# Cross-attention with a routed FFN on one core: scores stacked into two matmuls a piece, q's first half projected ahead of the last tile's transposes, layer-norm statistics moved to ScalarE

## The chip, the core and the metric

The kernel runs on one core of one Trainium2 chip. The core has five engines that run in order and wait for each other by semaphores: PE (TensorE matmul; PEld is its weight load), DVE (VectorE), ACT (ScalarE), POOL (GpSimd) and SP (SyncE, which issues transfers). The metric is the device time of one execution in microseconds, lower is better.

## The reference, cut to what matters

`x` is 4 x 1024 rows of 256; the context has 77 keys per batch; there are 16 heads of 16.

```python
def attention(query, ctx, mask):                 # query = layernorm(x)
    q, k, v = query @ Wq.T + bq, ctx @ Wk.T + bk, ctx @ Wv.T + bv   # split in 16 heads
    scores = q @ k.T / sqrt(16);  scores[mask == 0] = -1e9
    return (softmax(scores) @ v).merge_heads() @ Wo.T + bo
x = x + attention(layernorm(x), ctx, mask)
x = x + ffn(layernorm(x))      # top-2 of 8 experts by a softmax gate, plus a shared expert
```

## The kernel before

**Numbers in two parts.** A matmul operand is rounded to a high part (HI) and the rest is kept as a low part (LO). `product` (L1461) makes three matmuls into the same PSUM bank: HI x HI, HI x LO and LO x HI. For an operand that PE itself made, ScalarE writes HI from PSUM (`high`) and VectorE writes LO = PSUM - HI (`low`); the product waits for both.

**Steps.** Stage one is written out as steps s = -1 to 7. A step takes one group of 512 rows (four tiles t = 0..3 of 128) through attention; beside that it finishes the group before (output projection `out_proj`, second layer norm, gate, top-2 routing, scatter of the rows) and begins the next one (first layer norm `ln1`, transposes of the normalised rows `xn`, q projection `q_half`). The order on each engine is the order of the code in that engine's own `step`; nothing reorders it. Step 0 has no group before it and step 7 none after it. Stage two (shared expert, experts by row lists, final sums) starts behind step 7.

**Scores.** `scores(s, t)` (L1500) multiplies q of a tile (stationary, 128 rows of q by 128 tokens) with `kbd`, the keys spread to one block per head, 8 heads in each half c of the 256 q rows. The 1232 columns (16 heads x 77) go to three banks SB[0..2] in pieces of 462, 154 + 308 and 308 columns, three matmuls each: 12 per tile. VectorE's `softmax` takes the maximum per head (`mx`, L1091) and writes the difference (`prob`, L1098); the next tile's scores wait until a bank is read. ScalarE's `exp_tile` (L758) follows, PE transposes the probabilities in three parts (`probs_T`, L1534), ScalarE copies each part out (`probT_tile`, L766), PE multiplies with the values (`probs_V`, L1545), and VectorE divides by the row sums (`norm`, L1115 and L1119). `probs_T` has two banks for three parts, so its third part waits until the first is copied out.

**q.** `q_half(c)` is 6 matmuls of 512 columns into GB[c] (ps6, ps7). ScalarE writes `qT` HI of that half (L890), VectorE `qT` LO (L1265), one instruction of 128 partitions x 512 each. The next step's scores wait for q_lo.

**The handoff from step to step** on VectorE is: q LO, `norm` of tile 3, `softmax` of the next step's tile 0, `low` of the attention output (`attnT`, L1010). Then PE starts `out_proj` (24 matmuls, L1465, after PE's transposes of `attn`). The start of `out_proj` is used below as the mark of a step.

**Layer norm 1.** VectorE's `ln1` computes mean and variance of the next group (BATCH_NORM_STATS2 and AGGREGATE, L994 and L999, two per tile) ahead of `norm` of tile 0; GpSimd makes scale and shift from them (`scale_shift`); ScalarE applies them (`normalise`, L773).

Of the kernel before, what the change touches and what calls it, by code (L numbers as in the profile page):

```python
# [10 lines left out]
ALU = mybir.AluOpType  # L11
# [66 lines left out]
C_END = C_TAILID + 2 * E  # L78
# [16 lines left out]
def xattn_ffn_kernel(nc, x, ctxT, mask, mask_rows, wq, wk, wv, wo, bq, bk, bv, bo, gate, w13, w2, b13, b2,  # L95
# [7 lines left out]
    with ExitStack() as ctx:  # L103
# [43 lines left out]
        kval = sb1("kval", [P, DC, B, SK])  # L147
        kfill = sb1("kfill", [P, DC, B, SK])
# [129 lines left out]
        rowhead = cst[:, C_ROWH:C_ROWH + HH]  # L278
        headmask = cst[:, C_HEADM:C_HEADM + NCH * CH_HEADS]
# [57 lines left out]
        sa_ok, ra_ok, sb_ok = (event(n) for n in ("sa_ok", "ra_ok", "sb_ok"))  # L337
        ra_out, rb_out, wb_ok = event("ra_out", 16), event("rb_out", 32), event("wb_ok")
# [242 lines left out]
        def _(pool):  # L581
# [46 lines left out]
            def keys_filled():  # L628
# [7 lines left out]
                made(nc.gpsimd.tensor_tensor(lo, full, f32(hi), ALU.subtract))  # L636

# [12 lines left out]
            def kbd_blocks(b):  # L650
                for c in range(DC):
                    for hl, k in ((HI, khi), (LO, klo)):
                        last = nc.gpsimd.tensor_tensor(
                            kbd[:, b, hl, c, :].rearrange("p (h k) -> p h k", k=SK),
                            f32(k[:, c, b, :]).unsqueeze(1).broadcast_to([P, HH, SK]),
                            rowhead.unsqueeze(2).broadcast_to([P, HH, SK]), ALU.mult)
                last.then_inc(s_kbd, 1)

# [20 lines left out]
            def step(s, ffn, att, front):  # L679
# [3 lines left out]
                if front:  # L683
                    scale_shift(s + 1, mv1, ve1, ng1, rs1, nm1, ln1_mv, ln1_ve, ln1_rs, ln1_nm, xn_ok)
# [63 lines left out]
        def _(act):  # L748
# [27 lines left out]

            def scale_rows(g, tiles):
# [58 lines left out]
            def step(s, ffn, att, front):  # L836
# [45 lines left out]
                if att:  # L882
                    probT_tile(s, 3)
                if front:
# [98 lines left out]
        def _(dve):  # L983
# [63 lines left out]

            def other_sums():
# [3 lines left out]
            def key_blocks(c):  # L1052
                if c == 0:
                    dve.wait_ge(s_cst, 16)
                for hl, k in ((HI, khi), (LO, klo)):
                    last = nc.vector.tensor_tensor(
                        kbd[:, 0, hl, c, :].rearrange("p (h k) -> p h k", k=SK),
                        f32(k[:, c, 0, :]).unsqueeze(1).broadcast_to([P, HH, SK]),
                        rowhead.unsqueeze(2).broadcast_to([P, HH, SK]), ALU.mult)
# [76 lines left out]
            def route_top(g):  # L1136
# [5 lines left out]
                for t in range(TT):  # L1142
# [4 lines left out]
                                        ALU.subtract).then_inc(d_ok.sem, 1)  # L1147
                for t in range(TT):
# [54 lines left out]
            def step(s, ffn, att, front):  # L1203
# [23 lines left out]
                elif front:  # L1227
                    ln1(s + 1)
# [13 lines left out]
                if ffn:  # L1242
                    route_top(s - 1)
                if front:
                    low(s + 1, xnT, GB, xnT_hi, xnT_lo)
                if s == -1:
                    key_blocks(0)
                    first_values()
                    link(nc.vector.tensor_copy(base[:, :], cap8))
                    nc.vector.tensor_copy(tri_b[:, :], cst[:, C_TRI:C_TRI + P]).then_inc(s_dve0, 1)  # L1250
                    chain[0] += 1
                if att:
# [5 lines left out]
                if ffn:  # L1258
                    route_pos(s - 1, RKB)
                if front:  # L1260
                    for c in range(DC):
                        if s == -1 and c == 1:
                            key_blocks(1)
                        q_hi.wait(dve, s + 1, c)
                        nc.vector.scalar_tensor_tensor(qT[:, LO, c, :], GB[c][:, :], bq_sb[:, c:c + 1],  # L1265
# [609 lines left out]
```

## Time and profile before

| | |
|---|---|
| time, median of 3 runs | 623.62 us (621.92 to 624.73) |
| the profiled execution: time; span | 624.39 us; 622.6 us |
| mean granted TensorE clock | 0.993 of full speed |
| busy share PE, PEld, DVE, ACT, POOL | 96, 85, 78, 50, 39% |
| step-to-step distance of `out_proj`, steps 2 to 7 | 32.83 us (96.99 to 261.15 us) |

The span runs from the first to the last instruction; the time has 1.8 us more around it. Steps 0 to 7 take the stretch from about 26 to 285 us. A busy share is an average over the whole span and over stages with different limits; PE's is counted from matmuls that overlap each other.

### The profile page before, as it was taken

To read this page: it belongs to the slowest core of one execution; us is meant where nothing else is said; L and a number is where in the kernel's file an instruction comes from. 1 tells how busy PE (TensorE), PEld (TensorE's weight loads), DVE (VectorE), ACT (ScalarE), POOL (GpSimd) and SP (SyncE) were. 2 spreads that over 40 slices of the span, in tenths; PEclk is the share of its full clock that TensorE was granted. 3 is DMA by queue.
4 is the path that set the end of the run, shared out by engine and by line. 5 is a ranking of instruction groups with operands and counts; after the bars stand their busy time and mean duration, and the time that the engine had idled before them with its cause. 6 is when DMAs were issued, how large, how long until landed. Compare 5 with 4: busy or idle time off the path is not lost.

```text
span 622.6 us, 13463 instructions
## 1 busy us (share of the span) xinstructions
PE 595.0 (96%) x4000; PEld 528.9 (85%) x4000; DVE 483.5 (78%) x1172; ACT 312.2 (50%) x637; POOL 243.0 (39%) x354
## 2 busy tenths in 40 slices
PE   5899999999999999999999999999999999999997
PEld 3898898989989989898887888888888788878886
DVE  4796879797888878886587768888888788857665
ACT  3344557667575858576675434343344334422322
POOL 3449303526170707262627414444444444430000
PEclk9799999999999999999999999999999999999999
DMA  6301232525257525058559573333323333338993
GB/s 208 102 2 34 69 103 68 171 68 172 67 197 281 170 105 177 27 183 298 214 177 348 197 237 103 105 98 109 105 95 97 110 104 103 95 120 271 368 354 112
DMA packets 58859, 93.78 MB, mean 151 GB/s; under 512 B 5832, under 2 KB 48072, under 8 KB 56488
## 3 DMA queue, kind: packets, MB, share of 16 engines
q1 hardware_dynamic: 49648, 70.45, 34.3%
q0 software_dynamic: 7136, 19.96, 9.2%
q10 hardware_dynamic: 2008, 2.52, 1.2%
q8 instruction: 35, 0.57, 0.4%
q14 instruction: 32, 0.26, 0.1%
HBM read 54.09 MB, written 38.83 MB: 149 GB/s over the span
## 4 chain that ended last, share of the span: by engine, by line
PE 58%; DMA 14%; DVE 12%; issue 7%; ACT 7%; POOL 1%; SPq 1%; DVEq 0%; ACTq 0%; POOLq 0%
PE ps L1465 37%; DMA ys_scratch<-ye,yidx 10%; PE ps L1545 9%; PE ps L1534 5%; ACT xn L773 3%; PE ps L1458 3%; DMA xs<-xs_scratch 2%; DVE prob L1098 2%; PE ps L1588 2%; DVE attnT L1010 2%; DVE gf L1306 2%; PE ps L1751 1%; ACT we_sb L834 1%; PE ps L1494 1%; ACT probT L766 1%
## 5 line engine op out<-in xcount | busy, mean ns | idle before, releaser
L737 POOL DMA_INDIRECT ys_scratch<-ye,yidx x71 | 69.6, 981 | 111.1 <-DMA ys_scratch<-ye,yidx 80.3
L1465 PE MATMUL ps<-we_sb,xsT 128*128 x426 | 110.4, 394 | 0.7 <-issue 0.7
L1465 PE MATMUL ps<-x2t_sb,sw_sb 128*128 128x512 f32 (+1 forms) x384 | 93.0, 392 | 0.0
L1465 PEld LDWEIGHTS ps<-we_sb,xsT 128*128 128x128 f32 x426 | 75.2, 188 | 13.2 <-issue 0.8
L1465 PEld LDWEIGHTS ps<-x2t_sb,sw_sb 128*128 128x128 f32 x384 | 70.2, 188 | 13.4
L948 ACT ACTIVATE hT<-ps 128x256 fp32r<-128x256 f32 x71 | 27.3, 384 | 106.8 <-PE ps L1774 106.8
L675 POOL DMA_INDIRECT xs_scratch<-scaled,posi x64 | 67.2, 1050 | 26.3 <-issue 17.1
L1545 PE MATMUL ps<-vblk,probT 128*128 128x102 f32 x640 | 76.1, 274 | 0.0
L1545 PEld LDWEIGHTS ps<-vblk,probT 128*128 128x128 f32 x640 | 74.6, 192 | 0.7
L766 ACT ACTIVATE probT<-ps 128x512 f32<-128x512 f32 (+1 forms) x96 | 46.7, 522 | 46.6 <-PE ps L1534 46.3
L1384 DVE TENSOR_TENSOR hb<-ps,b_sb 128x512 f32<-128x512 f32 x71 | 49.1, 692 | 25.7 <-PE ps L1465 25.5
L1465 PE MATMUL ps<-we_sb,hT 128*128 x426 | 68.3, 296 | 0.3 <-DVE hT L1390 0.3
L1465 PE MATMUL ps<-kbd,qT 128*128 128x308 f32 (+2 forms) x384 | 68.0, 323 | 0.6
L1465 PEld LDWEIGHTS ps<-kbd,qT 128*128 128x128 f32 x384 | 55.9, 190 | 6.9 <-DVE prob L1098 5.0
L643 POOL TENSOR_SCALAR ve<-mv 128x4 f32<-128x4 f32 x16 | 3.6, 225 | 140.2 <-DVE mv L999 139.6
L1465 PEld LDWEIGHTS ps<-we_sb,hT 128*128 128x128 f32 x426 | 55.3, 189 | 0.6 <-issue 0.5
L1091 DVE TENSOR_REDUCE mx<-ps 128x6 f32<-128x462 f32 (+1 forms) x96 | 53.4, 576 | 2.8 <-PE ps L1465 1.6
L1465 PEld LDWEIGHTS ps<-sw_sb,gs 128*128 128x128 f32 x384 | 48.9, 190 | 6.9 <-DVE gs L1311 5.0
L1465 PE MATMUL ps<-sw_sb,gs 128*128 128x256 f32 x384 | 52.0, 285 | 2.6 <-DVE gs L1311 2.0
L1098 DVE TENSOR_TENSOR prob<-ps,mx 128x462 f32<-128x462 f32 (+1 forms) x96 | 52.4, 573 | 0.0
L1534 PE MATMUL ps<-cst,prob 128*128 128x128 f32 x320 | 46.5, 276 | 2.3 <-ACT probT L766 2.3
L758 ACT ACTIVATE prob<-prob 128x1232 f32<-128x1232 f32 x32 | 39.3, 1227 | 13.6 <-DVE prob L1098 12.7
(169 smaller groups left out, 1026.6 us busy)
## 6 DMA issues: line engine op xcount, KB each, us to landing
xs<-xs_scratch SPq DMA_DIRECT2D x71, 130.0 KB, 2.0
x2t_scratch<-x2T SPq DMA_DIRECT2D x8, 1024.0 KB, 4.4
x2t_sb<-x2t_scratch SPq DMA_DIRECT2D x7, 1024.0 KB, 8.5
xa<-in_x SPq DMA_DIRECT2D x8, 512.0 KB, 6.1
xr<-in_x SPq DMA_DIRECT2D x8, 512.0 KB, 4.7
x_scratch<-x SPq DMA_DIRECT2D x8, 512.0 KB, 3.2
we_sb<-in_w SPq DMA_DIRECT2D x8, 512.0 KB, 6.2
y_b<-ys_scratch SPq DMA_DIRECT2D x8, 512.0 KB, 6.3
```

The costliest lines, as they stand in the source:

```text
L675: pool.indirect_dma_start(xs_d, bass.IndirectOffsetOnAxis(posi[:, i:i + 1], 0), scaled[:, g % 2, i, :], None,).then_inc(scat.sem, 16)
L737: pool.indirect_dma_start(ys_d, bass.IndirectOffsetOnAxis(yidx[:, t % NY:t % NY + 1], 0), ye[:, j, :], None).then_inc(y_out[j].sem, 16)
L758: nc.scalar.activation(prob[:, t % 2, 0:HK], prob[:, t % 2, 0:HK], ACT.Exp).then_inc(exp_done.sem, 1)
L766: nc.scalar.activation(probT[:, 4 * j:4 * j + n, :], PTB[(3 * t + j) % 2][:, 0:n * P].rearrange("p (c t) -> p c t", t=P), ACT.Copy).then_i ...
L773: last = nc.scalar.activation(dst[:, t, :], src[:, t, :], ACT.Identity, bias=nm[:, t:t + 1], scale=rs[:, t:t + 1])
L948: nc.scalar.activation(hT[:, (j + 1) % 2, HI], ps[4 + (j + 1) % 2][:, 0:HID].rearrange("p (c t) -> p c t", t=P), ACT.Copy).then_inc(hT_hi. ...
L1091: nc.vector.reduce_max(mx[:, h0:h1], SB[j][:, 0:(h1 - h0) * SK].rearrange("p (h k) -> p h k", k=SK), axis=AX).then_inc(mx_done.sem, 1)
L1098: nc.vector.tensor_tensor(pr[:, h0:h1, :], SB[j][:, 0:(h1 - h0) * SK].rearrange("p (h k) -> p h k", k=SK), mx[:, h0:h1].unsqueeze(2).broad ...
L1384: nc.vector.tensor_tensor(hb[:, j, :], ps[2 + j % 2][:, :], b13_sb[:, e, :].rearrange("p a n -> p (a n)"), ALU.add).then_inc(hb_ok.sem, 1)
L1465: ins = nc.tensor.matmul(o, lhsT(a), rhs(b), start=first and n == 0, stop=last and n == len(PASSES) - 1, **kw)
L1534: last = nc.tensor.transpose(PTB[(3 * t + j) % 2][:, (ch % 4) * P:(ch % 4 + 1) * P], prob[:, t % 2, ch * P:(ch + 1) * P], ident)
L1545: last = nc.tensor.matmul(PVB[:, c0:c0 + VN], probT[:, ch, :], vblk[:, b, ch, :].rearrange("p a n -> p (a n)"), start=(ch == 0), stop=(ch ...
```

## The change

Four parts, all in stage one:

1. **Stacked scores.** `qT` is no longer HI in one plane and LO in another. For each group g of 4 heads (64 rows) of a half, plane g holds HI in the rows of that group and LO of the same heads in the other 64 rows. The HI block of `kbd` is built from `kvf`, in which the keys of a group stand in both halves of the rows, so one matmul gives HI x HI + LO x HI; a second with the unchanged LO block gives HI x LO. A piece may not cross a group, so the 462 columns of SB[0] become 308 + 154: five pieces of two matmuls, 10 per tile. To fill the planes, ScalarE writes q HI in two instructions of 64 partitions x 512 per half, and VectorE q LO in two of 64 x 512, writing to the other 64 partitions.
2. **Order of q.** PE runs `q_half(0)` ahead of tile 3's `probs_T`; ScalarE writes q HI of half 0 ahead of `probT_tile(s, 3)`; VectorE does the routing indices (`route_index`) behind `low` of `xn`, and q LO of half 0 ahead of `route_pos`. The next step's first scores wait for half 0 only.
3. **Statistics.** For steps from 0 on, ScalarE computes ln1's sums with its accumulator output: `row_means` (4 instructions, at the end of a step) and `row_squares` (2 instructions behind the first two parts of `probT_tile(s, 0)`, 2 behind `exp_tile(s, 1)`). VectorE's `ln1` leaves these steps.
4. **Keys.** VectorE (batch 0, `first_keys_twice`, in the prologue) and GpSimd (the others, in step 0) each make four copies to fill `kvf`.

```diff
 # ScalarE, step
-                    probT_tile(s, 0)
+                    probT_tile(s, 0, (0, 1))
+                    if front:
+                        row_squares(s + 1, (0, 1))
+                    probT_tile(s, 0, (2,))
                     exp_tile(s, 1)
+                    if front:
+                        row_squares(s + 1, (2, 3))
...
-                if att:
+                if att and not front:
                     probT_tile(s, 3)
                 if front:
                     s_done.wait(act, s)
...
                     for c in range(DC):
+                        if c and att:
+                            probT_tile(s, 3)
                         q_done.wait(act, s + 1, c)
-                        nc.scalar.activation(qT[:, HI, c, :], GB[c][:, :], ACT.Identity,
-                                             bias=bq_sb[:, c:c + 1]).then_inc(q_hi.sem, 1)
+                        for g, r in enumerate(HALVES):
+                            last = nc.scalar.activation(qT[r, g, c, :], GB[c][r, :], ACT.Identity,
+                                                        bias=bq_sb[r, c:c + 1])
+                        last.then_inc(q_hi.sem, 1)
+                if s + 2 < NG:
+                    row_means(s + 2)
 # ScalarE, new
+            def row_means(g):
+                x_in.wait(act, g)
+                for t in range(TT):
+                    last = nc.scalar.activation(xn[:, t, :], xa[:, t, :], ACT.Copy, scale=-1.0 / D,
+                                                accum_out=mv1[:, t, 0:1])
+                last.then_inc(mean1_ok.sem, 1)
+            def row_squares(g, tiles):
+                mean1_ok.wait(act, g - 1)
+                for t in tiles:
+                    last = nc.scalar.activation(xn[:, t, :], xa[:, t, :], ACT.Square, bias=mv1[:, t, 0:1],
+                                                accum_out=mv1[:, t, 1:2])
...
 # VectorE, step
-                elif front:
-                    ln1(s + 1)
...
                 if front:
                     low(s + 1, xnT, GB, xnT_hi, xnT_lo)
...
+                if ffn and front:
+                    route_index(s - 1)
...
                     for c in range(DC):
+                        if ffn and c:
+                            route_pos(s - 1, RKB)
                         q_hi.wait(dve, s + 1, c)
-                        nc.vector.scalar_tensor_tensor(qT[:, LO, c, :], GB[c][:, :], bq_sb[:, c:c + 1],
-                                                       f32(qT[:, HI, c, :]), ALU.add, ALU.subtract
-                                                       ).then_inc(q_lo.sem, 1)
+                        for g, r in enumerate(HALVES):
+                            last = nc.vector.scalar_tensor_tensor(qT[HALVES[1 - g], g, c, :], GB[c][r, :],
+                                                                  bq_sb[r, c:c + 1], f32(qT[r, g, c, :]),
+                                                                  ALU.add, ALU.subtract)
+                        last.then_inc(q_lo.sem, 1)
                 if att:
                     norm(s, 3)
 # PE
                 def score(o, half, c0, c1):
-                    return product(o, lambda hl: qT[:, hl, half, t * P:(t + 1) * P],
-                                   lambda hl: kbd[:, b, hl, half, c0:c1].rearrange("p a n -> p (a n)"))
+                    g = c0 // (HH // 2 * SK)
+                    for hl in (HI, LO):
+                        ins = nc.tensor.matmul(o, qT[:, g, half, t * P:(t + 1) * P],
+                                               kbd[:, b, hl, half, c0:c1].rearrange("p a n -> p (a n)"),
+                                               start=hl == HI, stop=hl == LO)
+                    return ins
...
-                score(SB[0][:, 0:n0], 0, 0, n0).then_inc(s_done.sem, 1)
+                score(SB[0][:, 0:nh], 0, 0, nh)
+                score(SB[0][:, nh:n0], 0, nh, n0).then_inc(s_done.sem, 1)
...
                 if att:
                     probs_V(s, 2)
-                    probs_T(s, 3, (0, 1))
...
                     q_half(0)
                 if att:
+                    probs_T(s, 3, (0, 1))
```

How the instructions stand now, near the end of a step. ScalarE, from the high part of the transposed rows `xnT` to the next step's `attnT`; first before, then with the change (ps3 and ps4 are the banks of the transposed probabilities, ps6 and ps7 those of the two q halves):

```order
L792 ACTIVATE xnT<-ps7 128x512
L802 ACTIVATE etop<-dtop 128x32
L766 ACTIVATE probT<-ps4 128x512
L766 ACTIVATE probT<-ps3 128x512
L766 ACTIVATE probT<-ps4 128x256
L890 ACTIVATE qT<-ps6,bq_sb 128x512
L890 ACTIVATE qT<-ps7,bq_sb 128x512
L792 ACTIVATE attnT<-ps6 128x512
```

The changed kernel, the same place on ScalarE:

```order
L829 ACTIVATE xnT<-ps7 128x512
L839 ACTIVATE etop<-dtop 128x32
L935 ACTIVATE qT<-ps6,bq_sb 64x512 x2
L788 ACTIVATE probT<-ps4 128x512
L788 ACTIVATE probT<-ps3 128x512
L788 ACTIVATE probT<-ps4 128x256
L935 ACTIVATE qT<-ps7,bq_sb 64x512 x2
L802 ACTIVATE xn,mv1<-xa 128x256 x4
```

The pair for q's half 0 now stands ahead of the first copy-out of tile 3's probabilities, half 1 is a pair too, and the four `row_means` stand ahead of `attnT`. PE, from `probs_V` of tile 2 to that of tile 3, before:

```order
L1545 MATMUL ps5<-vblk,probT 128x102 x10
L1534 MATMUL ps4<-cst,prob 128x128 x4
L1534 MATMUL ps3<-cst,prob 128x128 x4
L1465 MATMUL ps6<-xnT,wq_sb 128x512 x6
L1553 MATMUL ps4<-sel,tri_b 128x32
...
L1534 MATMUL ps4<-cst,prob 128x128 x2
L1465 MATMUL ps7<-xnT,wq_sb 128x512 x6
```

The changed kernel, the same place on PE:

```order
L1618 MATMUL ps5<-vblk,probT 128x102 x10
L1531 MATMUL ps6<-xnT,wq_sb 128x512 x6
L1607 MATMUL ps4<-cst,prob 128x128 x4
L1607 MATMUL ps3<-cst,prob 128x128 x4
L1626 MATMUL ps4<-sel,tri_b 128x32
...
L1607 MATMUL ps4<-cst,prob 128x128 x2
L1531 MATMUL ps7<-xnT,wq_sb 128x512 x6
```

`q_half(0)` (ps6) moved ahead of the eight transposes of tile 3; the ranks and the last two transposes, which wait for the copy-out of ps4, stay between them and `q_half(1)` (ps7). VectorE at the same place, from `low` of `xn` to `norm` of tile 3, with the change (before, the routing indices stood ahead of the first row, `route_pos` ahead of both q LO instructions, and each of these was one row of 128x512):

```order
L1058 TENSOR_TENSOR xnT<-ps7,xnT 128x512
L1208 MAX_INDEX topi<-top,logits 128x8 x4
...
L1226 TENSOR_TENSOR wtop<-etop,ersum 128x8
L1329 SCALAR_TENSOR_TENSOR qT<-ps6,bq_sb,qT 64x512 x2
L1234 TENSOR_TENSOR posA<-ps4,base 128x32
...
L1329 SCALAR_TENSOR_TENSOR qT<-ps7,bq_sb,qT 64x512 x2
L1172 RECIPROCAL rsum<-ps5 128x16
L1176 TENSOR_TENSOR attn<-ps5,rsum 128x256
```

`norm` of tile 3 (the last two rows) stands behind the pair for half 1, which waits for ScalarE's pair for half 1.

## Rows read from the trace of the kernel before

**Rows 1.** The page's part 1: busy time, share and instructions of each engine.
```profile
PE 595.0 (96%) x4000; PEld 528.9 (85%) x4000; DVE 483.5 (78%) x1172; ACT 312.2 (50%) x637; POOL 243.0 (39%) x354
```

**Rows 2.** The chain that ended last, whole span: start, us, what.
```profile
53.43 1.67 PE ps L1465 x6
...
64.20 2.99 PE ps L1465 x24
...
96.99 3.02 PE ps L1465 x24
...
261.15 3.00 PE ps L1465 x24
```

**Rows 3.** The same chain, asked for 161 to 196 us (step 5 into 6).
```profile
162.70 3.01 PE ps L1465 x24
...
166.58 1.81 PE ps L1465 x12
...
172.70 2.07 ACT xn L773 x4
...
183.98 0.87 PE ps L1534 x8
...
184.85 1.39 PE ps L1465 x6
...
186.36 0.28 PE ps L1534 x2
...
186.64 1.40 PE ps L1465 x6
...
188.04 2.21 PE ps L1545 x20
...
194.19 1.29 DVE attnT L1010 x2
```

**Rows 4.** ScalarE in order of time: start, us, what, [idle before, releaser].
```profile
162.62 3.29 ACT L784 ACTIVATE scaled<-xn,wtop 128x256 f32<-128x256 f32 x8
...
168.65 0.38 ACT L766 ACTIVATE probT<-ps 128x256 f32<-128x256 f32 x1 [1.38 <-PE ps L1534]
...
171.29 1.51 ACT L766 ACTIVATE probT<-ps 128x512 f32<-128x512 f32 x3 [1.15 <-PE ps L1534]
...
184.45 1.09 ACT L766 ACTIVATE probT<-ps 128x512 f32<-128x512 f32 x2 [1.18 <-PE ps L1534]
...
186.95 0.69 ACT L890 ACTIVATE qT<-ps,bq_sb 128x512 fp32r<-128x512 f32 x1
...
192.56 1.09 ACT L792 ACTIVATE attnT<-ps 128x512 fp32r<-128x512 f32 x2 [3.80 <-PE ps L1458]
```

**Rows 5.** VectorE in order of time, the same stretch.
```profile
168.63 1.37 DVE L994 BATCH_NORM_STATS2 st<-xa 128x6 f32<-128x256 f32 x4
...
170.86 0.26 DVE L1115 RECIPROCAL rsum<-ps 128x16 f32<-128x16 f32 x1 [0.37 <-PE ps L1545]
...
171.49 1.17 DVE L1091 TENSOR_REDUCE mx<-ps 128x6 f32<-128x462 f32 x2
...
176.40 1.29 DVE L1010 TENSOR_TENSOR x2T<-ps,x2T 128x512 fp32r<-128x512 f32 x2 [1.05 <-ACT x2T L792]
...
182.78 1.27 DVE L1010 TENSOR_TENSOR xnT<-ps,xnT 128x512 fp32r<-128x512 f32 x2
...
188.79 0.75 DVE L1265 SCALAR_TENSOR_TENSOR qT<-ps,bq_sb,qT 128x512 fp32r<-128x512 f32 x1 [0.27 <-ACT qT L890]
...
190.28 0.26 DVE L1115 RECIPROCAL rsum<-ps 128x16 f32<-128x16 f32 x1 [0.74 <-PE ps L1545]
...
191.01 1.41 DVE L1091 TENSOR_REDUCE mx<-ps 128x6 f32<-128x462 f32 x2
```

**Rows 6.** VectorE in order of time, the prologue.
```profile
16.70 1.29 DVE L1010 TENSOR_TENSOR xnT<-ps,xnT 128x512 fp32r<-128x512 f32 x2 [2.23 <-ACT xnT L792]
```

**Rows 7.** Groups by shape, 10 to 26 us: count, busy us, mean ns, idle.
```profile
L813 ACT ACTIVATE vb<-ps 77x256 f32<-77x256 f32 x4 | 1.2, 386 | 0.0
```

More of the change, by code:

```diff
@@ L77 @@
 C_TAILID = C_IDS + 2 * TT
-C_END = C_TAILID + 2 * E
+C_ROW4 = C_TAILID + 2 * E
+C_END = C_ROW4 + HH
 class Event:
@@ L636, in keys_filled @@
                 made(nc.gpsimd.tensor_tensor(lo, full, f32(hi), ALU.subtract))
+                for g, src in enumerate(HALVES):
+                    for dst in HALVES:
+                        made(nc.gpsimd.tensor_copy(kvf[dst, g, :, 1:B, :].bitcast(F32R), kT[src, :, 1:B, :]))
             def scale_shift(g, mv, ve, ng, rs, nm, mv_ok, ve_ok, rs_ok, nm_ok, used):
@@ L651, in kbd_blocks, with scale_shift_sums @@
                 for c in range(DC):
[L652 to L656, printed above, removed]
-                last.then_inc(s_kbd, 1)
+                    nc.gpsimd.tensor_tensor(
+                        kbd[:, b, HI, c, :].rearrange("p (g h k) -> p g h k", g=2, k=SK),
+                        kvf[:, :, c, b, :].unsqueeze(2).broadcast_to([P, 2, HH // 2, SK]),
+                        rowhead4.unsqueeze(3).broadcast_to([P, 2, HH // 2, SK]), ALU.mult)
+                    last = nc.gpsimd.tensor_tensor(
+                        kbd[:, b, LO, c, :].rearrange("p (h k) -> p h k", k=SK),
+                        f32(klo[:, c, b, :]).unsqueeze(1).broadcast_to([P, HH, SK]),
+                        rowhead.unsqueeze(2).broadcast_to([P, HH, SK]), ALU.mult)
+                last.then_inc(s_kbd, 1)
+            def scale_shift_sums(g):
+                sum1_ok.wait(pool, g - 1)
+                xn_ok.wait(pool, g - 1)
+                apart(pool)
+                nc.gpsimd.tensor_scalar(ve1[:, :], mv1[:, :, 1], 1.0 / D, EPS, ALU.mult, ALU.add).then_inc(ln1_ve.sem, 1)
+                ln1_ve.wait(pool, g)
+                nc.gpsimd.tensor_tensor(rs1[:, :], ve1[:, :], neghalf[:, :], ALU.pow).then_inc(ln1_rs.sem, 1)
+                ln1_rs.wait(pool, g)
+                nc.gpsimd.tensor_tensor(nm1[:, :], mv1[:, :, 0], rs1[:, :], ALU.mult).then_inc(ln1_nm.sem, 1)
             def scatter(g):
@@ L775, in normalise @@
                 last.then_inc(done.sem, 1)
+            def row_means(g):
[9 more added lines that the diff above has]
+                                                accum_out=mv1[:, t, 1:2])
+                if tiles[-1] == TT - 1:
+                    last.then_inc(sum1_ok.sem, 1)
             def scale_rows(g, tiles):
@@ L1046, in first_keys, with first_keys_twice @@
                 link(nc.vector.tensor_tensor(lo, full, f32(hi), ALU.subtract))
+            def first_keys_twice():
+                for g, src in enumerate(HALVES):
+                    for dst in HALVES:
+                        last = nc.vector.tensor_copy(kvf[dst, g, :, 0, :].bitcast(F32R), kT[src, :, 0, :])
+                link(last)
             def other_sums():
@@ L1054, in key_blocks @@
                     dve.wait_ge(s_cst, 16)
[L1055 to L1059, printed above, removed]
+                nc.vector.tensor_tensor(
+                    kbd[:, 0, HI, c, :].rearrange("p (g h k) -> p g h k", g=2, k=SK),
+                    kvf[:, :, c, 0, :].unsqueeze(2).broadcast_to([P, 2, HH // 2, SK]),
+                    rowhead4.unsqueeze(3).broadcast_to([P, 2, HH // 2, SK]), ALU.mult)
+                last = nc.vector.tensor_tensor(
+                    kbd[:, 0, LO, c, :].rearrange("p (h k) -> p h k", k=SK),
+                    f32(klo[:, c, 0, :]).unsqueeze(1).broadcast_to([P, HH, SK]),
+                    rowhead.unsqueeze(2).broadcast_to([P, HH, SK]), ALU.mult)
                 if c == DC - 1:
@@ L1243, in step @@
                     route_top(s - 1)
+                    if not front:
+                        route_index(s - 1)
                 if front:
@@ L1257, in step @@
                     raw_low(LATE_SPLIT[s])
-                if ffn:
+                if ffn and not front:
                     route_pos(s - 1, RKB)
@@ L1501, in scores @@
                 if t == 0:
-                    q_lo.wait(pe, s)
+                    q_lo.wait(pe, s, 0)
                 if isinstance(s, int) and s < GB_B * 2 and s % GB_B == 0 and t == 0:
@@ L1835 @@
     consts[:, C_ROWH:C_ROWH + HH] = (row // DK)[:, None] == np.arange(HH)
+    consts[:, C_ROW4:C_ROW4 + HH] = (row % (P // 2) // DK)[:, None] == np.arange(HH) % (HH // 2)
     pair = (np.arange(NCH) * P)[None, :] + row[:, None]
```

26 lines of the change are left out of this document (18 added, 8 removed).

## The prediction, made before the changed kernel ran

> **What bounds the kernel now.** I read the page's busy shares first, then the chain of work that ended last, then the order of time on ScalarE and VectorE for one step.
>
> The page shows PE busy 96% of the span, VectorE 78%, ScalarE 50% [rows 1]. That looks like a PE-bound kernel, in which fewer matmuls are fewer microseconds. The chain says it less simply. From step 2 to step 7 `out_proj` starts 32.83 us apart ((261.15 - 96.99) / 5) [rows 2], and inside a step the chain leaves PE at two kinds of place. One is the step's end: from `probs_V` of tile 3 (188.04 + 2.21 = 190.25 us) [rows 3] VectorE alone carries it, with `norm` at 190.28, the maxima at 191.01 [rows 5] and `low` of the attention output at 194.19, which ends at 195.48 [rows 3]; `out_proj` starts 0.04 later, at 195.52. PE has two groups of scores in that stretch, but they are not what it waits for. The other is a handoff by ScalarE: `normalise` at 172.70 [rows 3], released by the copy-out of tile 1's probabilities, for which ScalarE had waited 1.15 us on PE [rows 4]. Downstream of it VectorE's `low` of x2T had waited 1.05 us for ScalarE [rows 5]. So PE, ScalarE and VectorE are coupled within less than a microsecond, and a gain counts only where no second engine stands at the same place.
>
> **What the change costs and gives, along step 5 of the trace** (mark: `out_proj` at 162.70 [rows 3]).
>
> *Scores.* A group of 12 takes 1.81 us. Per matmul: 6 of 512 columns take 1.39, so 0.232; 20 of 102 columns take 2.21, so 0.11; 24 of 256 take 3.01, so 0.125 [rows 3]. Between the last two points, 308 columns cost about 0.147 and 154 about 0.11. The new ten (six of 308, four of 154) are 0.88 + 0.44 = 1.32 us: 0.49 saved a tile, 2.0 a step, 15.7 over 32 tiles. What of it counts:
>
> - Tiles 0 and 1 lie at the step's end, beside VectorE's softmax. VectorE's first two maxima took 1.41 us at 191.01, where the second waited for scores, against 1.17 elsewhere [rows 5]: 0.24 counts.
> - Tile 2 lies on the chain ahead of the copy-out of tile 1's probabilities: 0.49 counts if ScalarE keeps up.
> - Tile 3 lies beside `low` of x2T and the softmax behind it, which start by ScalarE's time: nothing counts up to `q_half(0)`.
>
> *Squares on ScalarE.* Without accumulating, 8 such instructions take 3.29 us, 0.41 each [rows 4]; with two operands per partition, 4 take 2.07, 0.52 each [rows 3]. No row has an accumulator output. Bounds: 0.41 (it is free) to 0.82 (a second instruction of the same length). I take 0.50. ScalarE waited 1.38 us before 168.65 and 1.15 before 171.29 [rows 4], and both times PE now comes 0.49 earlier. Free at 167.27, two squares end at 168.27 (PE is ready at 168.16); the copy and the exponential, which took 1.49 to 170.14, end at 169.76; two squares end at 170.76; PE is ready at 170.80. So they fit exactly at 0.50. At 0.82 they end at 172.04: 1.24 late, once a step. The four means stand in the 3.80 us in which ScalarE waits before `attnT` [rows 4]: hidden, and 3.3 us even at the upper bound.
>
> *VectorE without ln1.* 1.37 us of statistics and the aggregates behind them go, but `norm` of tile 0 waited 0.37 us for PE after them [rows 5]. With PE 0.49 earlier they would just have touched: worth up to 0.1, taken as 0, and the same holds for the indices moved behind `low` of xn, whose start is then set by ScalarE.
>
> *Up to q_half(0).* The chain comes 0.49 earlier from the copy-out on: `low` of xn, at 182.78 for 1.27 [rows 5], ends at 183.56. PE, two tiles' savings ahead, is through with `probs_V(2)` at 183.98 [rows 3] - 0.98 = 183.00 and waits 0.6. A group that starts behind such a wait took 1.67 in step 0 [rows 2], not 1.39: `q_half(0)` runs 183.60 to 185.27, 0.97 earlier than before (184.85 + 1.39 = 186.24) [rows 3].
>
> *q's halves on 64 partitions.* One instruction on 128 x 512 took 0.69 on ScalarE [rows 4] and 0.75 on VectorE [rows 5]. Does one on 64 partitions take half? Four copies of 77 x 256 averaged 0.386 us [rows 7]; a copy of 128 x 256 took 0.38 [rows 4]: the partitions don't count. Bounds per pair: 0.69 and 0.75 (half each) to 1.38 and 1.50 (no overlap). Two copies of 512 took 1.09 [rows 4], about 0.10 less than twice one. I take 1.28 on ScalarE and 1.41 on VectorE.
>
> *From q_half(0) to q_half(1).* Before, ScalarE's copy-out of tile 3's first part (184.45, after 1.18 us idle [rows 4]) ran beside `q_half(0)`, and PE went straight on. Now q HI of half 0 occupies ScalarE from 185.31 to 186.59, while PE transposes tile 3's eight parts (0.87 [rows 3]) until 186.14. The copy-out overlaps by 0.10 and ends at 187.08; PE, waiting for that bank, has been idle 1.0 us. Ranks and the last two transposes took 0.40 (186.24 to 186.64), `q_half(1)` 1.40 [rows 3]: it ends at 188.92, before at 188.04. The 0.97 us won have become 0.88 lost. This is what is late next when the matmuls leave.
>
> *To the next out_proj.* Before, `norm` of tile 3 started at 190.28, after 0.74 us of waiting for PE [rows 5]. Now two pairs stand between: q HI to 190.24, q LO to 191.69, `norm` at 191.71, 1.43 late. Queued behind it are the whole softmax, `attnT` and so `out_proj`. With the 0.24 of the second maximum back, `out_proj` starts 1.19 late: a step of 34.0 us.
>
> The Trainium skill (VectorE: DVE Perf Modes, section Two Vector instructions with no wait between them) says that an instruction whose first input or output starts in another group of 32 partitions than the last one's starts only when the earlier ones have finished. By that q LO's pair is 1.50, not 1.41, and a step 0.09 longer; no row here shows it.
>
> *Outside steps 1 to 6.* Step 0: 0.3 (first maxima), 0.49 (tile 2) and 0.3 (tile 3, where VectorE waits for PE) come before its `q_half(0)` at 53.43 [rows 2]; from 52.33 the same walk without ranks ends 0.75 late, and the pairs at the end add 0.31: `out_proj` of step 1, at 64.20 [rows 2], comes 1.1 late. Step 7 has no next group, so no q, no squares: it gains 0.7 from tiles 2 and 3. VectorE's four key copies in the prologue stand in a wait of 2.23 us [rows 6]; without it they would cost about 1. GpSimd's are read first in step 2, 30 us later. Stage two keeps its order and shifts as a whole.
>
> *Sum.* 6 x 1.19 + 1.1 - 0.7 = +7.5 us. Against the profiled execution, 624.39, that is 631.9; the median of the three runs is 0.77 lower, so 631.
>
> **Rivals.**
>
> - *PE is the bound after all.* The score groups pass through in full: -15.7, 608 us; if only tiles 2 and 3 do, -7.8, 616. For it: 96% busy, and the chain lies on PE for most of a step. Against: the step's end is VectorE's already, and ScalarE's pair now precedes a copy-out that PE needs. It decides if that copy-out is done by the end of the eight transposes, or little later: it can end at 186.30 (185.71 + 0.59), if the pair costs under 0.5 us. The Trainium skill (Perfetto Trace Analysis, section Identifying the Most-Contended Engine) would judge PE by its weight loads, and call the engine with the highest share the one to relieve. By that, 85% for PEld [rows 1] against 78% for VectorE, this rival would win.
> - *The pairs cost like one instruction.* Then `q_half(1)` ends 0.29 late, `norm` waits for `probs_V` again and is 0.30 late, and with 0.24 back a step is 0.06 longer: 6 x 0.06, about nothing in step 0, -0.7 in step 7: 623. Against: [rows 7].
> - *The accumulating instructions are long.* At 0.82, 1.24 more a step: 6 x 1.24 + 7.5 = +14.9, 638.5. Nothing in the trace speaks for or against.
>
> **How the numbers follow.** The walk as written 0.60; long squares 0.12; cheap pairs 0.13; PE bound 0.15. About 0.5%, 3.1 us, is what a measurement of this kernel can tell from no change. Slower than that: the first two and little else, 0.71. Same: mostly the cheap pairs, 0.14. Faster: 0.15. The range leaves out the PE-bound case and the tail above long squares: 621 to 638. The walk's own range, with prices between the bounds but no rival in full, is 626 to 635.
>
> **What would show it.** Right: `out_proj` about 34 us apart; ten matmuls of scores in about 1.3 us; 64 x 512 instructions of 0.69 and 0.75 us; PE waiting about 1 us for ScalarE's `probT` between `q_half(0)` and `q_half(1)`; `norm` of tile 3 released by VectorE's own q LO rather than by PE. Wrong: steps of 31 us, or a copy-out of tile 3 that is there when PE asks; a granted clock that falls in PE's new waits would add to the time and is not in the sum.

## The result and the profile after

The changed kernel takes 643.84 us (median of 4, 639.65 to 648.53) against 622.97 for the kernel before: ratio 1.0334, 95% interval 1.0257 to 1.0411. A second set gave 643.26 (639.3 to 651.01), ratio 1.0307 (1.0262 to 1.0351). Slower was forecast, and 631 us: the sign held, the size was 13 us short. Medians and ranges are over all runs, while the ratios leave out the few runs that lie over 1.5% above the fastest of their kernel (651.01 is one).

The profiled execution took 639.65 us, span 637.84, which is 15.28 more than the span before. Two lines of the page, the second the granted TensorE clock in tenths of full speed, in 40 slices of the span:

```profile
PE 586.9 (92%) x3936; PEld 520.5 (82%) x3936; DVE 485.6 (76%) x1136; ACT 348.4 (55%) x765; POOL 243.8 (38%) x351
...
PEclk9899998999999998998999999999999999999999
```

PE has 64 matmuls fewer and is 8 us less busy than in [rows 1], and the program is longer. The chain of work that ended last, at the marks and inside step 5 (start, us, what):

```profile
64.86 3.00 PE ps L1531 x24
...
99.43 4.61 PE ps L1531 x24
...
174.04 1.29 PE ps L1576 x10
...
190.98 1.68 PE ps L1531 x6
...
195.35 1.41 PE ps L1531 x6
...
204.73 3.00 PE ps L1531 x24
...
239.30 4.60 PE ps L1531 x24
...
275.46 3.01 PE ps L1531 x24
```

A group of scores takes 1.29 us, 0.52 less than in [rows 3], yet `out_proj` starts 34.57 us after the last one where it was 32.83 [rows 2]. Two steps are 36.17 and 36.16, and their `out_proj` took 4.6 us in place of 3.0. Each step by itself says why (stretch; its length, then how long PE, PEld, DVE, ACT and POOL were busy; the third number from the end is the granted clock):

```profile
64.86:99.43 34.57, 30.68 (x242) 28.13 (x242) 27.12 (x77) 23.91 (x54) 5.34 (x8) 1.00 0.23 77
99.43:135.60 36.17, 32.30 (x241) 29.74 (x242) 27.35 (x77) 27.10 (x62) 13.68 (x19) 0.95 0.32 103
...
170.16:204.73 34.57, 30.67 (x242) 28.11 (x242) 27.13 (x77) 27.11 (x62) 13.65 (x19) 1.00 0.59 209
...
239.30:275.46 36.16, 32.28 (x241) 29.71 (x241) 28.43 (x78) 26.34 (x55) 13.69 (x19) 0.95 0.26 89
```

So there are two losses: every step is 1.74 longer at full clock, and in some stretches the clock falls to half (1.2 GHz). Around the first fall behind the prologue:

```profile
98.00:99.40 1.40, 0.90 (x6) 0.65 (x6) 1.40 (x4) 1.19 (x2) 0.00 (x0) 1.00 0.00 0
99.50:102.80 3.30, 3.30 (x16) 3.30 (x17) 3.15 (x7) 3.14 (x8) 0.00 (x0) 0.50 0.02 5
102.90:104.20 1.30, 1.30 (x13) 1.30 (x13) 0.40 (x2) 0.00 (x0) 0.00 (x0) 1.00 0.00 0
```

What PE did in a step's second part, in order of time (start, us, what, [idle before, releaser]):

```profile
190.98 1.66 PE L1531 MATMUL ps<-xnT,wq_sb 128*128 128x512 f32 x6 [0.60 <-DVE xnT L1058]
...
194.79 0.19 PE L1626 MATMUL ps<-sel,tri_b 128*128 128x32 bf16 x1 [1.28 <-ACT probT L788]
...
199.83 0.83 PE L1576 MATMUL ps<-kbd,qT 128*128 128x308 f32 x4 [0.16 <-DVE qT L1329]
...
202.22 0.73 PE L1576 MATMUL ps<-kbd,qT 128*128 128x308 f32 x4 [0.54 <-DVE prob L1155]
203.15 1.05 PE L1576 MATMUL ps<-kbd,qT 128*128 128x154 f32 x6 [0.20 <-DVE prob L1155]
204.73 1.53 PE L1531 MATMUL ps<-wo_sb,attnT 128*128 128x256 f32 x11 [0.53 <-DVE attnT L1058]
```

The predicted wait is there, 1.28 us for ScalarE's copy-out between `q_half(0)` and `q_half(1)`, and five more stand behind or ahead of it, all released by VectorE.

### The profile page after: what moved, and what is told of

It reads as the page before. It is cut to its first block, busy times and chain, and to the rows that moved or that the text cites. A ratio compares the mean times of both kernels' runs of the same rounds, so it can differ in the third digit from the quotient of the medians.

```text
span 637.8 us, 13411 instructions
## 1 busy us (share of the span) xinstructions
PE 586.9 (92%) x3936; PEld 520.5 (82%) x3936; DVE 485.6 (76%) x1136; ACT 348.4 (55%) x765; POOL 243.8 (38%) x351
## 4 chain that ended last, share of the span: by engine, by line
PE 54%; DVE 20%; ACT 11%; issue 9%; DMA 4%; POOL 1%; DVEq 0%; SPq 0%; ACTq 0%; POOLq 0%
PE ps L1531 39%; PE ps L1618 4%; DVE prob L1155 4%; PE ps L1607 3%; DVE mx L1148 3%; PE ps L1576 2%; ACT qT L935 2%; ACT xn L795 2%; PE ps L1824 2%; ACT probT L788 2%; PE ps L1847 2%; DVE xnT L1058 2%; DMA ys_scratch<-ye,yidx 2%; DVE gf L1371 2%; DVE attnT L1058 2%
## 5 line engine op out<-in xcount | busy, mean ns | idle before, releaser
L1618 PE MATMUL ps<-vblk,probT 128*128 128x102 f32 x640 | 77.6, 277 | 0.0
L1618 PEld LDWEIGHTS ps<-vblk,probT 128*128 128x128 f32 x640 | 76.0, 195 | 0.6
L1576 PE MATMUL ps<-kbd,qT 128*128 128x308 f32 (+1 forms) x320 | 52.8, 304 | 6.4 <-DVE prob L1155 5.2
L650 POOL TENSOR_SCALAR ve<-mv 128x4 f32<-128x4 f32 x9 | 2.0, 225 | 144.9 <-DVE mv L1047 144.9
L1576 PEld LDWEIGHTS ps<-kbd,qT 128*128 128x128 f32 x320 | 43.1, 190 | 10.4 <-DVE prob L1155 7.9
```

What stands on the lines that cost most here:

```text
L1576: ins = nc.tensor.matmul(o, qT[:, g, half, t * P:(t + 1) * P], kbd[:, b, hl, half, c0:c1].rearrange("p a n -> p (a n)"), start=hl == HI, s ...
L1618: last = nc.tensor.matmul(PVB[:, c0:c0 + VN], probT[:, ch, :], vblk[:, b, ch, :].rearrange("p a n -> p (a n)"), start=(ch == 0), stop=(ch ...
```

## Experiments

Steps are taken between two starts of `out_proj` at full clock. Each ratio stands against runs of the kernel before on the same chip (medians of 623.96 to 624.75 us on the four chips used).

**The parts one by one.** First the statistics alone: `row_means`, `row_squares` and `scale_shift_sums` put into the kernel before, VectorE's `ln1` taken out:

```diff
-                elif front:
-                    ln1(s + 1)                    # VectorE
...
+                        row_squares(s + 1, (0, 1))    # ScalarE, as in the change
...
+                        row_squares(s + 1, (2, 3))
...
+                    row_means(s + 2)
```

> The kernel before, with only the third part of the change: ScalarE computes ln1's sums (four means, four squares a step), VectorE no longer does; scores and the order of q as before. My theory (the step's length is set by the chain q's first half, q HI, copy-out of tile 3, q's second half, q HI, q LO, norm of tile 3) says the squares fit into ScalarE's two waits of 1.38 and 1.15 us, since a pair took 0.98 us in the trace of the changed kernel, accumulator reads included: 622 to 624 us, steps of 32.8 us, no change. Rival, the statistics on ScalarE are what costs: 635 to 644 us, steps of 34 us or more.

The run took 625.68 us, ratio 1.0006 (0.998 to 1.0033), with steps of 32.8 to 32.9. That is above the 622 to 624 expected, but the kernel before took 624.73 on this chip: no cost can be told, and the rival falls. The changed kernel's ScalarE shows how they fit: two squares with their accumulator reads take 0.98 us, and ScalarE still waits 0.17 for PE behind the second two.

```profile
174.61 0.51 ACT L809 ACTIVATE xn<-xa,mv 128x256 f32<-128x256 f32 x1
175.01 0.20 ACT L809 ACTIVATION_READ_ACCUMULATOR xn<-xa,mv 128x1 f32 x1
...
178.23 1.51 ACT L788 ACTIVATE probT<-ps 128x512 f32<-128x512 f32 x3 [0.17 <-PE ps L1607]
```

Then the changed kernel with the old order of q on all three engines:

```diff
                     probs_V(s, 2)
+                    probs_T(s, 3, (0, 1))        # PE; no longer behind q_half(0)
...
-                        if c and att:             # ScalarE; whole copy-out ahead of q HI
-                            probT_tile(s, 3)
...
-                        if ffn and c:             # VectorE; positions ahead of q LO, indices as before
-                            route_pos(s - 1, RKB)
```

> The changed kernel with the old order: tile 3's first eight transposes ahead of q's first half on PE, its whole copy-out ahead of q HI on ScalarE, the indices and ranks' positions ahead of the q work on VectorE. Stacked scores, the 64-partition pairs (1.38 and 1.51 us) and the statistics on ScalarE stay. My theory: q's second half ends about 187.1 in the frame of the kernel before, q HI runs 186.0 to 188.75, q LO ends at 190.4, norm of tile 3 starts 0.1 to 0.2 later than before and the maxima give 0.24 back: steps of 32.7 to 32.8 us, 621 to 624 us in all, if the granted clock stays full; up to 3.3 us more (two falls of 1.6 us) if it falls in the waits. Rivals: the stacked scores with their pairs cost by themselves, 630 us or more; the statistics cost, 630 or more.

> As the run with the old order, but ln1's statistics are back on VectorE: stacked scores and pairs alone. My theory: VectorE's 1.77 us of statistics lie where it waited 0.37 us for PE, and PE comes 0.49 earlier there, so they are worth 0 to 0.1 us a step: 621 to 624 us, within 1 us of the run with the old order. Rival, the statistics moved are worth something on either engine: 2 us or more away from that run.

The old order gives 629.86 us, ratio 1.0068 (1.0032 to 1.0103); with ln1 back on VectorE as well, 631.69, ratio 1.0108 (1.0064 to 1.0151). At full clock the steps are as my theory has them, in both, but for the second (33.05 us in the first run; in the other, 34.62 with a fall of the clock):

```profile
166.33:199.04 32.71, 30.28 (x241) 27.98 (x242) 27.11 (x77) 27.00 (x62) 13.64 (x19) 1.00 0.58 210
```

```profile
167.66:200.36 32.70, 30.27 (x242) 27.97 (x242) 28.67 (x85) 23.45 (x46) 13.85 (x20) 1.00 0.58 210
```

PE is 1.75 us less busy in a step than before (32.03 in step 5), and the step is 0.11 shorter. The totals missed both expectations, and by them alone the rival (630 us or more) would stand. In both profiles the granted clock stands at half from about 26 to 39 or 40 us, in step 0, where the kernel before had it so from 17 to 24, and `out_proj` of step 1 starts at 67.9 and 67.6 in place of 64.20 [rows 2]. The same 14 us, with the old order and then in the kernel before (the count behind PE's time is its matmuls):

```profile
26.00:40.00 14.00, 14.00 (x68) 14.00 (x67) 11.07 (x22) 2.90 (x6) 3.60 (x4) 0.51 0.00 1
```

```profile
26.00:40.00 14.00, 13.40 (x108) 12.98 (x108) 12.74 (x30) 3.82 (x5) 6.19 (x11) 1.00 0.01 2
```

Whether the clock is all of the missing time, the last run of this section tests. Next the new order alone, on the kernel before, with whole q HI and q LO of 128 partitions (and the indices moved as in the change):

```diff
-                    probs_T(s, 3, (0, 1))         # PE, ahead of q_half(0)
+                    probs_T(s, 3, (0, 1))         # PE, behind it
...
+                        if c and att:             # ScalarE
+                            probT_tile(s, 3)
...
+                        if ffn and c:             # VectorE
+                            route_pos(s - 1, RKB)
```

> The kernel before with only the new order of q (q's first half ahead of tile 3's transposes, q HI of half 0 ahead of the copy-out, indices and positions later); whole 128-partition q HI and q LO of 0.69 and 0.75 us, scores of twelve matmuls, ln1 on VectorE. My theory: q's first half 184.1 to 185.5, q HI to 186.2, copy-out of tile 3's first part to 186.8, PE restarts, q's second half ends at 188.8 instead of 188.04, and norm of tile 3, released by PE's probs_V, is 0.75 us late: steps of 33.4 to 33.7 us, 626 to 629 us. Rival, the order is harmless by itself and only the pairs make it late: 622 to 624 us.

```profile
131.99:165.77 33.78, 32.48 (x249) 29.76 (x250) 27.65 (x83) 22.09 (x44) 13.87 (x20) 1.00 0.35 111
```

The run took 632.53 us, ratio 1.0125 (1.0085 to 1.0165), above the 626 to 629 expected. Steps of 33.78 are 0.95 longer than before, where 0.75 was expected; the rival falls. So the order costs by itself, and stacking with its pairs makes it dearer: 34.57 - 32.71 = 1.86 a step.

**The clock.** If PE's waits bring the falls, work in the waits takes them away. `fill` issues matmuls of 512 columns into a bank that nobody reads just then:

```diff
+                    if att and ffn:
+                        exp_done.wait(pe, s, 3)   # until the bank is free
+                        fill(SB[2], 2)            # ahead of q_half(0)
...
+                        fill(SB[2], 4)            # ahead of the ranks
...
+                        fill(PTB[0], 2)           # ahead of scores(s, 1)
...
+                        fill(PTB[0], 2)           # ahead of out_proj
```

> The changed kernel, with extra matmuls of 512 columns whose results nobody reads, put on PE into the waits of steps 1 to 6: two ahead of q's first half (wait 0.60 us), four ahead of the ranks (1.28), two ahead of tile 1's scores (0.54), two ahead of out_proj (0.53), 0.23 us each, so that each lies inside its wait. My theory on the rest of the loss (the granted clock falls to 1.2 GHz because of PE's new waits): the clock stays at 2.4 GHz from step 1 to 6, steps stay at 34.5 to 34.7 us, and the whole comes out at 633 to 638 us with a narrow spread. Rival (the falls have nothing to do with the waits, or come with any kernel of this shape): steps with a clock of 0.95 remain, and the median stays at 641 to 646 us.

> The changed kernel as it is, beside the others on one chip, for a second profile of its clock falls: 640 to 648 us; normal steps again 34.57 us, and steps in which the granted clock falls about 1.6 us longer, at places that need not be those of the first profile, but behind one of PE's waits.

Side by side: 640.26 us (638.65 to 642.2) with the fill, ratio 1.0263 (1.023 to 1.0295), and 643.26 without. All steps with the fill are 34.58 to 34.67 at a clock of 1.00; without it, two are 36.2 at 0.95, the same two as in the first profile. The falls from step 1 to 6 are gone, but the time missed its 633 to 638: the prologue and step 0 still had 10 us at half clock. So the same was done there, with unread transposes:

```diff
+                if s == -1:
+                    turn(PTB[0], 6)               # ahead of xn's transposes
...
+                if s == -1:
+                    turn(PTB[0], 12)              # ahead of q_half(0)
...
+                if s == 0 and t == 0:
+                    turn(SB[2], 6)                # ahead of the first scores; 4 inside them
...
+                    turn(GB[0], 10)               # ahead of pick_values(1)
```

> As the run of the changed kernel with unread matmuls in PE's waits, and the same in the prologue and step 0: 6 transposes ahead of xn's first transposes, 12 ahead of q's first half of step 0, 6 and 4 ahead of step 0's first scores and their second half, 10 ahead of the picked values. My theory (a half clock follows PE's waits, in the prologue too): out_proj of step 1 starts at 63 to 65 us in place of 67.5, the mean clock is 0.995 or more, the whole 635 to 638 us. Rival (the prologue's stretch at half clock is given by the chip at the start whatever PE does): 639 to 642 us.

```profile
99.60:134.16 34.56, 33.03 (x252) 29.52 (x252) 27.17 (x77) 27.14 (x62) 13.69 (x19) 1.00 0.33 108
```

```profile
PEclk9999999999999999999999999999999999999999
```

The run took 636.38 us (634.52 to 640.24), ratio 1.0197 (1.016 to 1.0234), with a mean clock of 0.998 to 1.000 in every execution; `out_proj` of step 1 starts at 65.03. It has more matmuls and takes 6.9 us less (643.26 - 636.38, on two chips whose kernels before differ by 0.3): that is the clock's part of the loss. My theory gives what is left to the chain through q, which is tested below. The control, the kernel before with the prologue's fill:

> The kernel before, with the prologue's unread transposes alone (6, 12, 6 and 10), as a control: steps unchanged at 32.83 us. My theory: its stretch at half clock (6.7 us at 17 to 24 us) becomes shorter, out_proj of step 1 comes 1 to 3 us earlier than 64.2, 621 to 624 us. Rival: nothing changes, or the extra transposes delay PE: 624 to 627 us.

The control took 624.89 us, ratio 1.0013 (0.9986 to 1.0039). `out_proj` of step 1 comes at 62.37, 1.8 earlier as expected, but the whole is not shorter and misses its 621 to 624; in the profile stage two gives the 1.8 back.

**The chain of q HI and q LO.** Its rows in the changed kernel, ScalarE's first, then VectorE's:

```profile
192.74 1.38 ACT L935 ACTIVATE qT<-ps,bq_sb 64x512 fp32r<-64x512 f32 x2 [2.53 <-PE ps L1531]
194.14 1.08 ACT L788 ACTIVATE probT<-ps 128x512 f32<-128x512 f32 x2
...
196.78 1.38 ACT L935 ACTIVATE qT<-ps,bq_sb 64x512 fp32r<-64x512 f32 x2 [1.01 <-PE ps L1531]
```

```profile
194.15 1.51 DVE L1329 SCALAR_TENSOR_TENSOR qT<-ps,bq_sb,qT 64x512 fp32r<-64x512 f32 x2 [0.85 <-ACT qT L935]
...
198.26 1.51 DVE L1329 SCALAR_TENSOR_TENSOR qT<-ps,bq_sb,qT 64x512 fp32r<-64x512 f32 x2 [1.69 <-ACT qT L935]
199.81 0.26 DVE L1172 RECIPROCAL rsum<-ps 128x16 f32<-128x16 f32 x1
```

`norm` of tile 3 (199.81) waits for nothing but VectorE's own q LO, where it had waited 0.74 us for PE [rows 5]. If this chain sets the step, a shorter q HI shortens it. In the old order, one instruction writes q HI to both planes, and q LO then overwrites the halves that are its own; and the third part of the copy-out goes behind q HI of half 0:

```diff
-                        for g, r in enumerate(HALVES):
-                            last = nc.scalar.activation(qT[r, g, c, :], GB[c][r, :], ...)
...
+                        nc.scalar.activation(qT[:, :, c, :],
+                                             GB[c][:, :].unsqueeze(1).broadcast_to([P, 2, TT * P]), ...)
+                        if c == 0 and att:
+                            probT_tile(s, 3, (2,))
```

> The kernel with the old order, with two edits: one ScalarE instruction writes q HI to both planes (128 partitions, 2 x 512 elements, broadcast) in place of the pair, about 1.1 us in place of 1.38, and VectorE's pair then overwrites the halves that take q LO; and ScalarE does q HI of half 0 between the second and third part of tile 3's copy-out, not behind all of it. My theory (the chain of q HI and q LO sets the step's end): norm of tile 3 starts 0.6 to 0.7 us earlier than with the old order, steps of 32.0 to 32.2 us against 32.71, 624 to 627 us, or 622 if the clock falls less because PE waits less. Rival (something else holds the step at 32.7 us): steps stay at 32.6 to 32.8 us, 629 to 631 us.

> As the run with short pairs, with two unread matmuls ahead of tile 1's scores and two ahead of out_proj in steps 1 to 6 (waits of about 0.5 us each). My theory on the clock: no fall from step 1 to 6, steps of 32.0 to 32.2 us, 620 to 624 us. Rival: same clock falls and the same time as with short pairs alone, or the extra matmuls delay PE and steps are 0.2 us or more longer.

The two runs took 628.57 us, ratio 1.0073 (1.0041 to 1.0106), and 632.24 with the fill, ratio 1.0122 (1.008 to 1.0164). Most steps stay at 32.84 in both (the longest 33.03): my expectations failed, steps and totals. VectorE's rows of the first show where:

```profile
184.93 0.19 DVE L1232 TENSOR_TENSOR posA<-ps,base 128x32 f32<-128x32 f32 x1 [2.21 <-ACT probT L788]
...
185.42 0.22 DVE L1243 TENSOR_REDUCE posf<-posM 128x8 f32<-128x64 f32 x1
185.67 3.06 DVE L1322 SCALAR_TENSOR_TENSOR qT<-ps,bq_sb,qT 64x512 fp32r<-64x512 f32 x4
```

I had moved the copy-out's third part back on ScalarE, and `route_pos` on VectorE waits for that part; q LO is queued behind it, and all four instructions of q LO then run one after the other. The fill kept the clock full from step 1 on, as expected, but in its profile step 0 ran at half clock from 25 to 42 us. Next, `route_pos` between the pairs:

```diff
-                if ffn:
+                if ffn and not front:
                     route_pos(s - 1, RKB)
...
+                        if ffn and c:
+                            route_pos(s - 1, RKB)
```

> As the run with short pairs, but VectorE computes the ranks' positions between q LO of half 0 and of half 1, not ahead of both. In that run q LO of half 0 started at 185.67 in step 4's frame, 0.03 us behind the positions, which had waited for the third part of tile 3's copy-out (at 184.83), though q HI of half 0 had ended at 184.56. My theory (the chain of q HI and q LO sets the step's end, and the positions stood in it): q LO of half 0 starts 1.1 us earlier, and norm of tile 3 about 0.4 us earlier, since the positions' 0.72 us now stand between the pairs: steps of 32.4 to 32.5 us against 32.84, 625 to 627 us. Rival (something else, such as PE's probs_V, holds the step): 32.8 us and 628 to 629.

> As the run with the positions between the pairs, with unread matmuls in PE's waits of steps 1 to 6 (two ahead of the second half of tile 0's scores, two ahead of tile 1's scores, two ahead of out_proj) and the prologue's transposes. My theory: steps of 32.4 to 32.6 us at full clock, out_proj of step 1 at 61 to 64 us, 618 to 622 us: faster than both kernels. Rival: the prologue stays slow, or the steps do not follow the q chain: 625 us or more.

```profile
164.90:197.39 32.49, 30.25 (x241) 27.96 (x241) 27.09 (x77) 26.38 (x60) 13.66 (x19) 1.00 0.57 212
```

Steps are 32.5 to 32.7, as expected: the chain through VectorE's q LO sets them. The times are 626.8 us, ratio 1.0004 (0.9972 to 1.0036; in the profile step 0 ran at half clock from 25 to 39 us), and with the waits filled 625.98, ratio 1.0017 (0.9991 to 1.0042), where 618 to 622 was expected. Neither beats the kernel before. The filled one reaches `out_proj` of step 7 at 257.67, 1.67 ahead of the control (259.34), and stage two loses it: PE's waits of over 0.3 us there add up to 11.7 us against 8.7. Over all the profiles this sum lies between 5.8 and 13.9. What decides it was not tried, so why the shorter steps bring nothing stays open.

Last, with the clock out of play: the two edits q HI in one instruction and the old order, each by itself put into the changed kernel with filled waits (with the old order, the waits that this order has).

> As the run of the changed kernel with all its waits filled, with one edit: ScalarE writes q HI to both planes in one instruction (128 partitions, 2 x 512, which took 1.11 us in the run with short pairs) in place of the pair of 64 partitions (1.38 us). My theory: both q HI stand in full on the chain of a step, the first ahead of tile 3's copy-out, the second ahead of q LO, so a step loses 2 x 0.27: 34.0 to 34.1 us against 34.57, and 632 to 634 us against 636.4. Rival (the new order costs what it costs through PE's restart and VectorE's positions, and ScalarE's pair is covered): steps of 34.3 us or more, 635 us or more.

> The run with the old order (stacked scores, pairs, statistics on ScalarE), with unread matmuls in PE's waits of steps 1 to 6 and of the prologue, so that the granted clock plays no part. My theory: steps of 32.7 us, out_proj of step 1 at 62 to 63 us, 623 to 626 us, the same as the kernel before; its difference to the changed kernel with filled waits (636.4) is then the new order's price with nothing else in it, 10 to 13 us. Rival (stacked scores and pairs cost something by themselves at full clock): 628 us or more.

```profile
132.42:166.34 33.92, 32.90 (x251) 29.55 (x251) 27.10 (x77) 26.38 (x60) 13.70 (x19) 1.00 0.32 110
```

```profile
128.80:161.50 32.70, 31.71 (x248) 28.75 (x248) 27.11 (x77) 27.01 (x62) 13.70 (x19) 1.00 0.34 114
```

They took 632.77 us (631.75 to 634.1), ratio 1.0134 (1.0102 to 1.0167), and 625.06, ratio 1.0017 (0.9989 to 1.0044). Both times are as expected; the steps of 33.92 are just below their 34.0 to 34.1. Half a microsecond of ScalarE's q HI, taken from two places of a step, shortens it by 0.65 (the copy-out, behind an instruction of 128 partitions, overlaps it by 0.1); the old order takes away all of what is left. At full clock the new order is worth 636.38 - 625.06 = 11.3 us of loss on top of stacked scores (7.8 on the kernel before: 632.53 - 624.73), and stacked scores, pairs and statistics in the old order together nothing that these runs can tell. That also settles the total of the first unfilled run with the old order: its 5.1 us over the kernel before (629.86 - 624.73) were the clock's. The run with ln1 on VectorE has no filled twin.

## Why the prediction was short

These are its own steps in turn, in the frame of the kernel before (the times of the changed kernel's step 5 less 7.46 us):

- *Scores* 1.29, forecast 1.32: right (the 0.147 for 308 columns comes from the points at 256 and 512 columns, not from "the last two"). *What of it counts*: right; `q_half(0)` starts at 183.52, forecast 183.60.
- *Squares fit at 0.50, means hidden, ln1 worth 0*: right, as the run with the statistics alone shows, and the old order with ln1 on either engine (32.71 and 32.70).
- *The pairs* 1.28 and 1.41: **missed**. They took 1.38 and 1.51, the upper bounds to within 0.01. I gave two instructions on different halves the overlap of 0.10 that two on the same 128 partitions have; they have none, nor has the copy-out behind the pair (192.74 + 1.38 = 194.12, it starts at 194.14). For VectorE, the rule that the prediction cites from the Trainium skill (VectorE: DVE Perf Modes, section Two Vector instructions with no wait between them) gave 1.50; the trace agrees, with 1.51.
- *Ranks and transposes 0.40*: **missed**, 0.56 (194.79 to 195.35), behind a wait of 1.28, where 1.0 was forecast. With the waits filled it is 0.56 as well, behind a wait of 0.36.
- *`q_half(1)`, `norm`, `out_proj`*: `norm` at 192.35 against 191.71, the step +1.74 against +1.19. The mechanism was right, released by q LO as foretold; these two terms, pairs and ranks, are the missing 0.55, 3.3 us over six steps.
- *Step 0, +1.1*: **missed**. Between the two kernels at full clock it is 65.03 - 62.37 = +2.66. The walk let `q_half(0)` come 1.09 earlier; it came 0.14 earlier (51.46 against 51.60). The prologue's own pairs were left out: VectorE ended q LO of step 0 at 25.54 in place of 23.29, and its first scores ended 0.7 us late. Of these 2.25 us the pairs are 1.57 (3.06 against 1.49); a cast ahead of them that took 0.78 in place of 0.23 is most of the rest, and why it did was not tried. In the first profile this was hidden (64.86 against 64.20), as the prologue there had 3.4 us at half clock and that of the kernel before 6.8.
- *Step 7, -0.7*: **missed**. From `out_proj` to stage two 25.77 us in place of 23.91. VectorE's `raw_low` took 2.90 us, beside GpSimd's addition, in place of 1.21 in the kernel before, where it came behind that addition; `low` of x2T, queued behind it, made PE wait:

```profile
286.70 2.90 DVE L1256 TENSOR_TENSOR sw_sb<-w_raw,sw_sb 128x1024 fp32r<-128x1024 f32 x1
```

```profile
286.14 2.38 POOL L720 TENSOR_TENSOR xr<-xr,bo_sb 128x1024 f32<-128x1024 f32 x1 [2.80 <-DMA xr<-in_x]
```

```profile
291.48 1.73 PE L1661 MATMUL ps<-gate_sb,x2T 128*128 128x96 f32 x14 [1.14 <-DVE x2T L1058]
```

  The Trainium skill (SBUF — State Buffer, section Who interferes with whom) says that a VectorE instruction with two inputs in SBUF and a GpSimd one that reads SBUF exclude each other, the first to issue going first. The row agrees: 1.08 us from the addition's end (288.52) to `raw_low`'s; in each of the 13 profiles in which the two overlap by over 0.4 us, `raw_low` took 1.5 to 2.9 us and ended 1.08 or 1.09 behind the addition. The clock fell 2.5 us after PE's wait, at 294.0. At full clock step 7 takes 23.79 against 24.00 in the control.
- *The clock*: named as a thing that would add, and **left out of the sum**; this term, put at nothing, was the largest miss: 6.9 us. The walk itself put a wait of 1 us and a later step's end into PE, and the trace of before already had a prologue at half clock around two waits of about 1.5 us.

In all: 7.5 us forecast; 12.8 between the two profiles at full clock (635.5 and 622.8); about 7 more by the clock.

The rivals: that PE is the bound is out, since stacking with the old order takes 1.75 us of PE's work from a step and 0.1 from its length. The rule that the prediction cites from the Trainium skill (Perfetto Trace Analysis, section Identifying the Most-Contended Engine), by which PE was the engine to relieve, did not hold here. Cheap pairs and long squares are out by their rows.

## What to carry to other kernels

A share of 96% did not make PE the bound: follow the last wait around the loop, and price what the change puts into that chain, here two half-width instructions for one, on two engines, ahead of a copy-out that PE needs. Matmuls saved on a PE that then waits can cost twice, once through the chain and once through the clock; filling the waits with unread matmuls is a cheap test that tells the two apart. When an item moves on one engine, look who waits for it on the others: `route_pos` undid a gain by waiting for a part of a copy-out that I had moved.

## What the runs showed of the hardware

- *The clock falls behind short waits.* From step 1 on, ten falls to half clock were seen in profiles of kernels with stacked scores, none in those with the old scores. Six began within 0.4 us of a start of `out_proj`, behind waits of 0.54, 0.20 and 0.53 us, and three in step 7, 2 to 3 us behind a wait of 0.8 to 1.1. The tenth came in stage two of the run with short pairs, at 488 us, 1.4 us behind a wait of 2.11 us for a transfer. The same waits brought none in the other steps, and where the waits were filled no fall was seen; what picks the step stays open.
- *Halves do not overlap on ScalarE.* Two instructions of 64 x 512 on different halves take 1.38 us, twice 0.69; one of 128 x 1024 with a broadcast input took 1.12.
- *An accumulator output* adds an instruction of 0.19 us, of which about 0.1 shows: a square starts 0.49 us after the last one, a scaling without accumulator 0.40 (no run has a square without one).
